# Three weight transposes per head step in place of four, and adding each pair directly behind its mixing

## The chip, the cores and the metric

The kernel runs on one core of a Trainium2 chip. The metric is the device time of one execution in microseconds; the median of repeated runs counts. Engines are named as in the profile: PE is TensorE's matmuls, PEld its weight loads, DVE is VectorE, ACT is ScalarE, POOL is GpSimd and SP is SyncE, which here only starts DMAs.

## What is computed

One pre-norm decoder layer on x of 8 batches x 128 tokens x 256 features, float32: an attention with a compressive memory over two segments of 64 tokens, a cross attention to a latent context, and a mixture of 8 experts with two picked per token. The change touches the first attention and the very end. The reference of the first, cut to its core (16 heads of 128, two segments per batch, the memory starts at zero):

```python
sigma_q = elu(qq) + 1
scores  = qq @ kk.T / sqrt(dk);  masked above the diagonal
att_dot = softmax(scores) @ vv
att_mem = sigma_q @ mem / (sigma_q @ z)
mem_new = mem + sigma_k.T @ (vv - sigma_k @ mem / (sigma_k @ z));  z_new = z + sum(sigma_k)
att     = sigmoid(beta) * att_mem + (1 - sigmoid(beta)) * att_dot
x       = x + att(all heads) @ Wo
```

With two segments the memory that the second segment reads holds the first segment alone, so `att_mem` of the second segment is a weighted sum of the first segment's values, with weights sigma_q sigma_k^T over their row sums. The end of the layer is `out = x + sum over the two picks of share * expert output`.

## The kernel before

`attention_phase` works on two halves of four batches (`HB` = 4, in two pairs, `HP` = 2), and in each half on 16 heads one after the other, so there are 32 head steps. `head_steps` unrolls the first step and the last three of a half and runs twelve in a loop of four at a time. Every engine has a program of its own; they meet at semaphores. Products of float32 that must be exact are split into a high and a low part and done as three products (`split_product`).

TensorE's program of a step (the function `step` under `block.tensor`) is, in order: project queries and keys of the next head (twelve products of 512 columns, six for each), project values of the head after that (twelve products of 256 columns, for one of the two batch pairs), wait for `weights_ready`, transpose the current head's weights (lines 854 to 858), add the causal mask and the scores of the next head (`soft_scores`, line 771 and 776), wait for `wt_ready` and `wt_near_ready`, mix the values (lines 870 to 878), and the linear scores of the next head (`linear_scores`, line 783).

The weights of a batch are three blocks of 64 x 64: the softmax weights of the first ("early") and of the second ("late") segment, and the linear weights of the second segment against the first. VectorE makes them (lines 608 to 612) in `weights`, two batches side by side on the 128 partitions, in three blocks per pair. TensorE transposes them per pair in two instructions: 128 columns (line 856) and the remaining 64 (line 857), into `t_ps` in bank 4. ScalarE copies partitions 0 to 63 of it (`near_weights`, line 418, 512 columns of which 384 matter), VectorE partitions 64 to 127 (line 629, 256 columns). The mixing then has, per batch, one "far" product (second segment's values, partitions 64 to 127, line 871) into bank 7 and one "near" product (first segment's values, partitions 0 to 63, line 875, the early block and the linear block together) into bank 5. ScalarE scales the results with the gate into `att` (`gate_products`, lines 491 and 493), and VectorE adds the memory part (`add_memory`, line 646).

ScalarE's program of a step: the softmax's exponential (line 500), `gate_products` of the step before, the high part of coming weights (lines 408 and 413), the copies of queries and keys out of PSUM (lines 432 and 434), relu and exponential for sigma (lines 436 and 438), `near_weights`, the copy of the values (line 445). VectorE's: row maximum and shift (lines 593 and 595), sums, inverse, weights, `add_memory`, low parts of coming weights (lines 635 and 639), the copy of the transposed weights (line 629), `sigma_of` (line 572).

At the start GpSimd makes the identity matrices, the mask and `mixed_b` (lines 304 to 321); TensorE, after some filler products (line 710), waits for all of them before it transposes x (line 701).

At the end of `expert_phase`, the picked expert rows come back from DRAM: SP starts the gathers, ScalarE scales those of the first pick (line 1703), VectorE mixes them with those of the second pick for all eight batches (line 1820), and then for all eight adds the rows that TensorE summed in PSUM, x among them (lines 1822 to 1825). TensorE's part is in four pairs of batches (lines 1930 to 1938, products at line 1923) that raise `tokens_done`. SP and ScalarE store the batches in turn as they are finished (lines 1557 to 1559 and 1704 to 1706).

## Time and profile before

| | us |
|---|---|
| median of 3 runs (lowest, highest) | 525.9 (524.2, 526.19) |
| profiled execution, device time | 523.24 |
| its span, first to last instruction | 521.2 |
| PE busy | 492.0 (94%) |
| PEld busy | 417.6 (80%) |
| DVE busy | 341.4 (65%) |
| ACT busy | 323.1 (62%) |
| POOL busy | 161.2 (31%) |

All times of rows are from the one profiled execution, counted from its first instruction. A row of the timeline gives start, length, engine, line, operation and tiles; rows of the same kind that follow each other are merged (x16 is sixteen instructions), and a bracket gives the idle time of the engine ahead of it and what ended it. A float32 product of TensorE is recorded as two passes, each with a weight load (LDWEIGHTS) and a MATMUL, a transpose or a product of a split part (fp32r) as one; the length of a MATMUL is modelled to the end of its drain, so products that follow each other closely overlap in the record, and the distance of their starts says what one costs. The head steps lie between about 20 and 271 us, the expert tiles between about 396 and 510 us.

### The profile page before, as it was taken

The page shows a single profiled execution, that of the slowest core. Times are in us where ns is not written, and L with a number is a line of the kernel's source. Part 1 is how long each engine was busy: PE and PEld are TensorE (multiplying, and loading weights), DVE is VectorE, ACT ScalarE, POOL GpSimd, SP SyncE. Part 2 cuts the span into 40 slices and gives each one's busy share as a digit, 9 for nine tenths or more (in the row PEclk, how much of TensorE's full clock was granted, in tenths as well). Part 3 has the DMA queues.
Part 4 walks back from the last instruction along what each step waited for, and adds up shares of the span by engine and source line. Part 5 has one row for each costly group of instructions (what it writes and reads, how often), then busy time and mean ns, then how long its engine had stood idle before and what let it go on. Part 6 is the DMA issues. An engine that isn't in the chain of part 4 may idle for free. (4 is left out here: it accounts for less than half of the span.)

```text
span 521.2 us, 11986 instructions
## 1 busy us (share of the span) xinstructions
PE 492.0 (94%) x4219; PEld 417.6 (80%) x4228; DVE 341.4 (65%) x735; ACT 323.1 (62%) x770; POOL 161.2 (31%) x186
## 2 busy tenths in 40 slices
PE   8999999999999999999999999999739999999996
PEld 4888888888898888888869977777537888888884
DVE  5777766667654666667639567678575676676675
ACT  4877777778525777777675168899413445445453
POOL 5630000012100000000000087999813476666310
PEclk9999999999999999999999999999959999999999
DMA  9711211121010121211000044343044656555546
GB/s 263 232 49 37 59 60 60 60 62 42 22 39 7 57 62 60 60 46 34 1 1 2 0 127 158 123 135 110 2 161 128 178 179 156 159 176 158 150 149 202
DMA packets 25124, 49.12 MB, mean 94 GB/s; under 512 B 3057, under 2 KB 12290, under 8 KB 25090
## 3 DMA queue, kind: packets, MB, share of 16 engines
q1 hardware_dynamic: 21602, 41.71, 26.1%
q0 software_dynamic: 2304, 6.04, 3.8%
q10 hardware_dynamic: 1184, 0.92, 0.6%
q8 instruction: 21, 0.34, 0.3%
q14 instruction: 13, 0.11, 0.1%
HBM read 42.48 MB, written 6.17 MB: 93 GB/s over the span
## 5 line engine op out<-in xcount | busy, mean ns | idle before, releaser
L1025 POOL MEMSET x_v_pad<- 128x1024 f32 x1 | 1.0, 952 | 167.5 <-POOLq L262 167.5
L629 DVE COPY a_weights_t<-psum 64x256 f32<-64x256 f32 x32 | 13.7, 428 | 59.2 <-PE psum L857 59.1
L717 PE MATMUL psum<-a_xt_hi,a_qk_hi 128*128 128x512 f32 x124 | 52.1, 420 | 0.0
L1100 ACT ACTIVATE x_probs<-psum,x_neg_max 128x128 f32<-128x128 f32 x128 | 45.8, 400 | 6.1 <-DVE x_neg_max L1158 6.1
L717 PE MATMUL psum<-a_xt_hi,a_qk_lo 128*128 128x512 f32 x124 | 48.6, 392 | 0.0
L717 PE MATMUL psum<-a_xt_lo,a_qk_hi 128*128 128x512 f32 x124 | 48.4, 391 | 0.0
L1680 ACT ACTIVATE e_inner_hi<-psum 128x512 fp32r<-128x512 f32 x23 | 13.8, 598 | 54.1 <-PE psum L1876 54.1
L1865 PE MATMUL psum<-expert_w_hi,e_x_hi 128*128 x92 | 38.5, 419 | 1.2 <-ACT e_x_hi L1660 1.2
L1797 DVE TENSOR_TENSOR e_inner_lo<-psum,e_inner_hi 128x512 fp32r<-128x512 f32 x23 | 15.9, 692 | 34.8 <-ACT e_inner_hi L1680 34.8
L871 PE MATMUL psum<-a_weights_t,a_v 64*128 64x64 f32 x256 | 34.9, 276 | 3.8 <-issue 2.6
L871 PEld LDWEIGHTS psum<-a_weights_t,a_v 64*128 64x128 f32 x256 | 31.0, 187 | 7.4 <-issue 5.0
L875 PE MATMUL psum<-a_weights_t,a_v 64*128 64x128 f32 x256 | 36.9, 284 | 0.0
L717 PE MATMUL psum<-a_wv_hi,a_xt_hi 128*128 128x256 f32 x128 | 36.2, 283 | 0.5 <-DVE x_sb L664 0.5
L1866 PE MATMUL psum<-expert_w_lo,e_x_hi 128*128 x92 | 36.3, 395 | 0.0
L1869 PE MATMUL psum<-expert_w_hi,e_x_lo 128*128 x92 | 36.3, 395 | 0.0
L717 PE MATMUL psum<-a_wv_hi,a_xt_lo 128*128 128x256 f32 x128 | 36.2, 283 | 0.0
L717 PE MATMUL psum<-a_wv_lo,a_xt_hi 128*128 128x256 f32 x128 | 36.2, 283 | 0.0
L500 ACT ACTIVATE a_probs<-a_shifted 128x256 f32<-128x256 f32 x32 | 13.4, 418 | 36.1 <-DVE a_shifted L595 36.1
L1061 POOL TENSOR_TENSOR expert_w_lo<-x_xn_t,expert_w_hi 128x1024 fp32r<-128x1024 f32 x14 | 33.0, 2361 | 1.1
L1581 POOL DMA_INDIRECT picks_dram<-x_wout,e_pick_row x21 | 21.0, 1002 | 36.7 <-DVE x_wout L1806 32.7
L802 PE MATMUL psum<-a_wo_hi,a_att_hi 128*128 128x256 f32 x128 | 31.1, 283 | 0.5 <-DVE a_att_hi L656 0.5
L386 POOL TENSOR_TENSOR a_wo_lo<-x_k_t,a_wo_hi 128x1024 fp32r<-128x1024 f32 x2 | 5.2, 2606 | 84.1 <-ACT a_wo_hi L473 84.1
(266 smaller groups left out, 1563.0 us busy)
## 6 DMA issues: line engine op xcount, KB each, us to landing
x_k_t<-in_expert_wo SPq DMA_DIRECT2D x23, 512.0 KB, 3.8
a_qk_raw<-in_wqk SPq DMA_DIRECT2D x32, 256.0 KB, 2.6
x_xn_t<-in_expert_w SPq DMA_DIRECT2D x14, 512.0 KB, 3.8
a_wv_raw<-in_wv SPq DMA_DIRECT2D x17, 256.0 KB, 2.8
xn_dram<-xn SPq DMA_DIRECT2D x2, 1024.0 KB
x_sb<-in_x SPq DMA_DIRECT2D x2, 512.0 KB, 4.7
x_k_t<-in_wo SPq DMA_DIRECT2D x1, 1024.0 KB, 10.4
x_v<-in_wo SPq DMA_DIRECT2D x1, 1024.0 KB, 12.9
```

The costliest lines, as they stand in the source:

```text
L717: last = pe.matmul(out, pick_l(left[a], k), pick_r(right[b], k), start=start and n == 0, stop=n == 3 * KD - 1, skip_group_check=not start)
L802: pe.matmul(o_ps[b % 2], hi[:, i, :], wo_hi[:, i, :], start=i == 0, stop=False)
L871: far = pe.matmul(far_ps[:, b, :], v_sb[SEG:P, s.slot, b, cols], weights_t[SEG:P, b // 2, late_place(b), :], start=True, stop=True)
L875: near = pe.matmul(near_ps[:, b, :, :], v_sb[0:SEG, s.slot, b, cols], weights_t[0:SEG, b // 2, both, :], start=True, stop=True)
L1061: pool.tensor_tensor(c.expert_w_lo[:, cols], raw_piece(n), c.expert_w_hi[:, cols], ALU.subtract).then_inc(w_split, 1)
L1100: last = act.activation(probs[:, ch, place, :], s_ps[ch][:, place, :], ACT.Exp, bias=neg_max[:, ch, place:place + 1], accum_out=sums[:, b ...
L1581: pool.indirect_dma_start(out=picks_dram, out_offset=bass.IndirectOffsetOnAxis(ap=pick_row[:, tile:tile + 1], axis=0), in_=y_rows[:, slot, ...
L1680: act.activation(inner_hi[:, slot, :, :], t_ps, ACT.Copy).then_inc(t_ready, 1)
L1797: dve.tensor_tensor(inner_lo[:, slot, :, :], t_ps, inner_hi[:, slot, :, :], ALU.subtract).then_inc(t_lo_ready, 1)
L1865: pe.matmul(h_ps[slot][i], x_hi[:, slot, k, :], c.expert_w_hi[:, cols], start=k == 0, stop=False)
L1866: pe.matmul(h_ps[slot][i], x_hi[:, slot, k, :], c.expert_w_lo[:, cols], start=False, stop=False)
L1869: last = pe.matmul(h_ps[slot][i], x_lo[:, slot, k, :], c.expert_w_hi[:, cols], start=False, stop=k == KD - 1)
```

## The change

In batches 2 and 3 of each half the two segments change places: x is transposed with a permuting matrix (`turned`, made by GpSimd at the start) in place of the identity, so that queries, keys and values of these batches come out with the second segment first. The late segment's values of batches 2 and 3 then lie on partitions 0 to 63 and the early ones on 64 to 127. With that the weights of all four batches fit three square blocks (`weights` is laid out as block, pair, column), and TensorE transposes them in three instructions of 128 x 128 per step. ScalarE's copy of the transposed weights takes 384 columns in place of 512, VectorE's 384 in place of 256. The mixing of batches 2 and 3 uses the partition halves the other way round; near and far sums of one pair lie in banks 5 and 6, those of the other in 6 and 5; values are projected into bank 7. Queries and keys are copied to places that leave gaps of 64 columns, so that the blocks that sigma reads keep an even distance; the mask and `mixed_b` lie in the gaps.

At the end VectorE works pair by pair: mixing of two batches, then the PSUM rows added to these two. SP stores three of the pairs in one DMA each; the last pair is stored as two batches, by SP and ScalarE.

The core of the diff:

```diff
-    weights = sb("a_weights", [P, HP, 3, SEG], F32)
-    weights_t = sb("a_weights_t", [P, HP, 4, SEG], F32)
+    weights = sb("a_weights", [P, 2, 3, SEG], F32)
+    soft_weights = weights[:, :, 1:3, :].rearrange("p g j t -> p j g t")
+    lin_weights = weights[:, :, 0, :]
+    weights_t = sb("a_weights_t", [P, 6, SEG], F32)
+    near_of = [c.bank[i][:, 0:4 * SEG].rearrange("p (g b s) -> p b g s", g=2, b=2) for i in (5, 6)]
+    far_of = [c.bank[i][:, 4 * SEG:6 * SEG].rearrange("p (b s) -> p b s", b=2) for i in (6, 5)]
+    v_ps, second_v_ps = (c.bank[i].rearrange("p (b n) -> p b n", b=2) for i in (7, 6))
...
+    def near_rows(b):
+        return slice(0, SEG) if b < HP else slice(SEG, P)
+    def far_rows(b):
+        return slice(SEG, P) if b < HP else slice(0, SEG)
+    def late_block(b):
+        return 2 * (b // 2) + 1 - b % 2
+    def near_blocks(b):
+        late, early = late_block(b), 4 + b % 2
+        return slice(late, early + 1, early - late)
...
+            pool.memset(turned[:, :], 0.0).then_inc(ident_zeroed, 1)
+            for first in (0, SEG):
+                half = turned[:, first:first + SEG]
+                pool.affine_select(out=half, in_=half, compare_op=ALU.not_equal, fill=1.0, base=first - SEG,
+                                   pattern=[[-1, SEG]], channel_multiplier=1).then_inc(turned_made, 1)
...
-                act.activation(weights_t[0:SEG, :, :, :], t_ps[0:SEG, :, :, :], ACT.Copy).then_inc(wt_near_ready, 1)
+                act.activation(weights_t[0:SEG, :, :], t_ps[0:SEG, :, :], ACT.Copy).then_inc(wt_near_ready, 1)
-                act.activation(qk[:, 0:TOK], q_ps[:, :], ACT.Copy).then_inc(qk_ready, 1)
+                act.activation(q_out, in_pairs(q_ps), ACT.Copy).then_inc(qk_ready, 1)
                 act.wait_ge(near_done, n + 1)
-                act.activation(att_of(h, 0), near_ps[:, :, 1, :], ACT.Copy, scale=gate[:, 1, bass.ds(h, 1)]).then_inc(att_ready, 1)
                 act.wait_ge(far_done, n + 1)
-                act.activation(att_of(h, 1), far_ps, ACT.Copy, scale=gate[:, 1, bass.ds(h, 1)]).then_inc(att_ready, 1)
+                act.activation(in_batch_pairs(att_of(h, 0)), early_ps, ACT.Copy, scale=gate[:, 1, bass.ds(h, 1)]).then_inc(att_ready, 1)
+                act.activation(in_batch_pairs(att_of(h, 1)), far_ps, ACT.Copy, scale=gate[:, 1, bass.ds(h, 1)]).then_inc(att_ready, 1)
...
-                dve.tensor_copy(weights_t[SEG:P, :, 0:2, :], t_ps[SEG:P, :, 0:2, :]).then_inc(wt_ready, 1)
+                dve.tensor_copy(weights_t[SEG:P, :, :], t_ps[SEG:P, :, :]).then_inc(wt_ready, 1)
...
+                    order = c.ident if b < HP else turned
+            pe.wait_ge(turned_made, 2)
             transpose_x(0)
-                for j in range(HP):
-                    flat = weights[:, j, :, :].rearrange("p g t -> p (g t)")
-                    pe.transpose(t_ps[:, j, 0:2, :].rearrange("p g s -> p (g s)"), flat[:, 0:2 * SEG], c.ident[:, :])
-                    last = pe.transpose(t_ps[0:SEG, j, 2:4, :].rearrange("p g s -> p (g s)"), flat[:, 2 * SEG:3 * SEG], c.ident[:, :])
+                flat = weights[:, :, :, :].rearrange("p g j t -> p (g j t)")
+                for n in range(3):
+                    last = pe.transpose(t_ps[:, 2 * n:2 * n + 2, :].rearrange("p g s -> p (g s)"), flat[:, n * P:(n + 1) * P], c.ident[:, :])
                 for b in range(HB):
-                    far = pe.matmul(far_ps[:, b, :], v_sb[SEG:P, s.slot, b, cols], weights_t[SEG:P, b // 2, late_place(b), :],
+                    rows = far_rows(b)
+                    far = pe.matmul(far_of[b // 2][:, b % 2, :], v_sb[rows, s.slot, b, cols], weights_t[rows, late_block(b), :],
                                     start=True, stop=True)
-                    near = pe.matmul(near_ps[:, b, :, :], v_sb[0:SEG, s.slot, b, cols], weights_t[0:SEG, b // 2, both, :],
+                    rows = near_rows(b)
+                    near = pe.matmul(near_of[b // 2][:, b % 2, :, :], v_sb[rows, s.slot, b, cols], weights_t[rows, near_blocks(b), :],
                                      start=True, stop=True)
...
+            for n in range(0, B - 2, 2):
+                b = TOKEN_ORDER[n]
+                sp.wait_ge(finished, n + 2)
+                sp.dma_start(out[b:b + 2].rearrange("b s d -> s b d"), c.x_sb[:, b:b + 2, :]).then_inc(out_stored, 16)
+            sp.wait_ge(finished, B - 1)
+            sp.dma_start(out[TOKEN_ORDER[B - 2]], c.x_sb[:, TOKEN_ORDER[B - 2], :]).then_inc(out_stored, 16)
...
-            for b in TOKEN_ORDER:
-                dve.wait_ge(gathered[1][b // 2], 16)
...
-            for n, b in enumerate(TOKEN_ORDER):
...
+            for first in range(0, B, 2):
+                pair = list(enumerate(TOKEN_ORDER))[first:first + 2]
+                dve.wait_ge(gathered[1][pair[0][1] // 2], 16)
+                for n, b in pair:
+                    dve.wait_ge(scaled, n + 1)
+                    dve.scalar_tensor_tensor(out=picked[1][:, b, :], in0=picked[1][:, b, :], scalar=share[:, 1, b:b + 1],
+                                             in1=picked[0][:, b, :], op0=ALU.mult, op1=ALU.add).then_inc(mixed, 1)
+                dve.wait_ge(tokens_done, first + 2)
+                for n, b in pair:
+                    dve.wait_ge(mixed, n + 1)
+                    dve.tensor_tensor(c.x_sb[:, b, :], picked[1][:, b, :], late_ps[b], ALU.add).then_inc(finished, 1)
```

## Rows read from the trace of the kernel before

**Rows 1.** Twelve head steps: length; busy PE, PEld, DVE, ACT, POOL; PEclk; DMA; GB/s.
```profile
38.31:124.03 85.72, 85.08 (x830) 72.91 (x829) 57.01 (x138) 65.79 (x129) 4.35 (x2) 1.00 0.18 56
```

**Rows 2.** Groups by line: operation, shapes, count, busy us, mean ns, idle before.
```profile
L418 ACT ACTIVATE a_weights_t<-psum 64x512 f32<-64x512 f32 x32 | 18.8, 589 | 0.2 <-PE psum L857 0.2
L1660 ACT ACTIVATE e_x_hi<-psum 128x256 fp32r<-128x256 f32 x23 | 8.7, 380 | 11.9 <-PE psum L1855 11.9
L629 DVE COPY a_weights_t<-psum 64x256 f32<-64x256 f32 x32 | 13.7, 428 | 59.2 <-PE psum L857 59.1
...
L1186 DVE COPY x_probs_t<-psum 128x512 f32<-128x512 f32 x16 | 11.0, 690 | 7.5 <-PE psum L1315 7.5
...
L717 PE MATMUL psum<-a_xt_hi,a_qk_lo 128*128 128x512 f32 x124 | 48.6, 392 | 0.0
L717 PE MATMUL psum<-a_wv_hi,a_xt_lo 128*128 128x256 f32 x128 | 36.2, 283 | 0.0
```

**Rows 3.** Timeline of one head step, TensorE: start us, length us, engine, line.
```profile
184.03 0.27 PE L856 MATMUL psum<-ident,a_weights 128*128 128x128 f32 x1
184.14 0.27 PE L857 MATMUL psum<-ident,a_weights 128*64 128x128 f32 x1
...
184.45 0.55 PEld L776 LDWEIGHTS psum<-a_qk 128*64 128x64 f32 x16 [0.21 <-issue]
...
185.11 0.18 PEld L871 LDWEIGHTS psum<-a_weights_t,a_v 64*128 64x128 f32 x1
185.14 0.18 PEld L875 LDWEIGHTS psum<-a_weights_t,a_v 64*128 64x128 f32 x1
185.22 0.19 PEld L871 LDWEIGHTS psum<-a_weights_t,a_v 64*128 64x128 f32 x1
...
186.23 0.45 PE L783 MATMUL psum<-a_sigma 128*64 128x65 f32 x8
```

**Rows 4.** The same step's timeline, ScalarE and VectorE.
```profile
183.87 0.63 ACT L438 ACTIVATE a_exp_neg<-a_relu_neg 128x512 f32<-128x512 f32 x1
184.45 0.59 ACT L418 ACTIVATE a_weights_t<-psum 64x512 f32<-64x512 f32 x1
184.45 0.43 DVE L629 COPY a_weights_t<-psum 64x256 f32<-64x256 f32 x1 [1.64 <-PE psum L857]
...
184.91 0.69 DVE L572 SCALAR_TENSOR_TENSOR a_sigma<-a_qk,a_exp_neg 128x512 f32<-128x512 f32 x1
184.94 0.58 ACT L445 ACTIVATE a_v<-psum 128x512 f32<-128x512 f32 x1
```

**Rows 5.** Timeline, two steps in which a copy comes late (the second step first).
```profile
32.51 0.32 PE L871 MATMUL psum<-a_weights_t,a_v 64*128 64x64 f32 x1 [0.51 <-DVE a_weights_t L629]
...
116.95 0.27 PE L857 MATMUL psum<-ident,a_weights 128*64 128x128 f32 x1
...
117.60 0.57 ACT L418 ACTIVATE a_weights_t<-psum 64x512 f32<-64x512 f32 x1
```

**Rows 6.** Timeline of the start, GpSimd's constants and TensorE's first transposes.
```profile
3.06 0.29 POOL L311 TENSOR_SCALAR_AFFINE_SELECT ident<-ident 128x128 f32<-128x128 f32 x1 [0.20 <-POOL a_mixed_b L307]
...
5.84 0.54 POOL L320 TENSOR_SCALAR_AFFINE_SELECT a_mixed_b<-a_mixed_b 128x128 bf16<-128x128 bf16 x1
...
7.91 1.11 PEld L701 LDWEIGHTS psum<-ident,xn 128*128 128x128 f32 x8 [0.80 <-issue]
```

**Rows 7.** Timeline of the end, VectorE, TensorE's last product and the stores.
```profile
510.73 0.88 DVE L1820 SCALAR_TENSOR_TENSOR x_v<-x_v,e_share,x_k_t 128x256 f32<-128x256 f32 x2
...
515.18 0.88 DVE L1820 SCALAR_TENSOR_TENSOR x_v<-x_v,e_share,x_k_t 128x256 f32<-128x256 f32 x2 [0.55 <-ACT x_k_t L1703]
...
515.84 0.28 PE L1923 MATMUL psum<-e_x_lo,e_late_hot 128*128 128x256 f32 x1
515.99 2.73 DVE L1825 TENSOR_TENSOR x_sb<-x_v,psum 128x256 f32<-128x256 f32 x8
...
516.76 2.32 ACTq L1706 DMA_DIRECT2D out<-x_sb  x4
```

More of the change, by code:

```diff
@@ L30 @@
 LN_EPS = 1e-5
-KV_BANKS = (0, 1, 6)
+KV_BANKS = (0, 1, 7)
 MASKED = -3.0e38
@@ L159, in attention_phase @@
     v_sb = sb("a_v", [P, 2, HB, GH * DK], F32)
[L162 removed]
+    qk = sb("a_qk", [P, 23 * SEG], F32)
     relu_neg = sb("a_relu_neg", [P, 2, HB, SEG], F32)
@@ L239, in in_offsets, with in_batch_pairs @@
         return columns.rearrange("p (g c r) -> p g c r", c=H, r=SEG // H)
+    def in_batch_pairs(rows):
+        return rows.rearrange("p (j i) s -> p j i s", i=2)
     def batch_of_att(b):
@@ L571, in sigma_of @@
                 dve.wait_ge(expneg_ready, n + 1)
-                dve.scalar_tensor_tensor(out=sigma[:, :, :, 0:SEG], in0=linear_in, scalar=1.0, in1=exp_neg[:, :, :, :],
+                dve.scalar_tensor_tensor(out=sigma[:, :, :, 0:SEG].rearrange("p a b t -> p (a b) t"), in0=linear_in, scalar=1.0,
+                                         in1=exp_neg[:, :, :, :].rearrange("p a b t -> p (a b) t"),
                                          op0=ALU.add, op1=ALU.max).then_inc(sigma_ready, 1)
@@ L644, in add_memory @@
                 dve.wait_ge(att_ready, n * 2 + 2)
-                out = att_of(h, 1)
-                dve.scalar_tensor_tensor(out=out, in0=near_ps[:, :, 0, :], scalar=gate[:, 0, bass.ds(h, 1)],
+                out = in_batch_pairs(att_of(h, 1))
+                dve.scalar_tensor_tensor(out=out, in0=memory_ps, scalar=gate[:, 0, bass.ds(h, 1)],
                                          in1=out, op0=ALU.mult, op1=ALU.add).then_inc(memory_added, 1)
@@ L1556, in _ @@
                     sp.dma_start(picked[k][:, b:b + 2, :], picks[k, :, b:b + 2, :]).then_inc(gathered[k][b // 2], 16)
-            for n in range(0, B, 2):
-                sp.wait_ge(finished, n + 1)
-                sp.dma_start(out[TOKEN_ORDER[n]], c.x_sb[:, TOKEN_ORDER[n], :]).then_inc(out_stored, 16)
-            sp.wait_ge(out_stored, 16 * B)
+            for n in range(0, B - 2, 2):
[4 more added lines that the diff above has]
+            sp.dma_start(out[TOKEN_ORDER[B - 2]], c.x_sb[:, TOKEN_ORDER[B - 2], :]).then_inc(out_stored, 16)
+            sp.wait_ge(out_stored, 16 * (B // 2 + 1))
         @block.gpsimd
@@ L1703, in _ @@
                 act.activation(picked[0][:, b, :], picked[0][:, b, :], ACT.Copy, scale=share[:, 0, b:b + 1]).then_inc(scaled, 1)
-            for n in range(1, B, 2):
-                act.wait_ge(finished, n + 1)
-                act.dma_start(out[TOKEN_ORDER[n]], c.x_sb[:, TOKEN_ORDER[n], :]).then_inc(out_stored, 16)
+            act.wait_ge(finished, B)
+            act.dma_start(out[TOKEN_ORDER[B - 1]], c.x_sb[:, TOKEN_ORDER[B - 1], :]).then_inc(out_stored, 16)
         @block.vector
```

62 lines of the change are left out of this document (32 added, 30 removed).

## Prediction

> **What bounds the kernel now.** I read the profile page first for the engine that is busy throughout, then the busy time by stretch, then the timeline of one head step, and last the timeline of the two ends of the kernel. In the stretch of twelve steps of the first half TensorE is busy 85.08 of 85.72 us, with the clock granted in full (its 2.4 GHz level) [rows 1]; the other engines have slack there. So a head step costs what TensorE issues in it, plus the places where it waits. The timeline of the step at 184 us shows one such place. The four transposes start 0.11 us apart; the last (started 184.14, 0.27 long) ends at 184.41, and at 184.45 ScalarE and VectorE start to copy the transposed weights out of PSUM [rows 3, 4]. Meanwhile TensorE does the mask product and the 16 passes of the next head's scores [rows 3]. The first weight load of the mixing products comes at 185.11, which is 0.07 us behind the end of ScalarE's copy (184.45 + 0.59) and still 0.11 us behind the end of the score loads (184.45 + 0.55) [rows 3, 4]. So the step is bound by TensorE up to the transposes, and then by ScalarE's copy with a very small margin over TensorE's own work. At the end of the kernel the last chain is different: TensorE's last product starts at 515.84, but VectorE does all eight final adds in one run from 515.99 to 518.72, and the last store follows [rows 7].
>
> **The change, part by part.** *Transposes.* Per head step one of four 128-column transposes goes. They are TensorE work with no gap between them, start to start 0.11 us [rows 3], so this takes 0.11 us from every step in which the mixing is released by the transposes.
>
> *The copies behind them.* ScalarE's copy shrinks from 512 to 384 columns, VectorE's grows from 256 to 384. From PSUM, ScalarE takes 380 ns for 256 and 589 for 512 columns, VectorE 428 and 690 [rows 2]; halfway this gives 485 and 559 ns. VectorE becomes the later one: starting 0.04 us behind the last transpose it ends at +0.60 and the load comes at +0.67, where it now comes at +0.70. ScalarE's copy is also held by its exponential, which runs until 184.50; consecutive ScalarE instructions overlap by about 0.10 us (the copy of the values starts at 184.94, the weights copy ends at 185.04), so it can start at 184.40 and end at 184.89, which in the shortened step is +0.59 [rows 4]. So the copies are worth 0.03 us per step if TensorE's own scores do not bind first, and nothing if they do; I take 0.03. VectorE's sigma, which stands behind its copy, then ends about 0.02 us later (now 185.60), and the linear scores that wait for it start at 186.23 now and 0.1 us earlier then [rows 3, 4]: still about half a microsecond of cover. If that cover went, each 0.1 us there would be 3 us in all.
>
> *Order of the mixing products.* Now every far product uses partitions 64 to 127 and every near one 0 to 63, so the two alternate strictly. Each is recorded as two passes. Loads of one half start 0.11 us apart (185.11, 185.22), those of the two halves 0.03 us apart [rows 3]: the two halves run side by side and the weight load sets the pace. After the change batches 2 and 3 use the halves the other way round, so the far product of batch 2 comes on the half that the near product of batch 1 has just used. If loads go out in program order, that far load waits for its half, and the near load of the other half goes out 0.03 us behind it: the stream slips once per step by the 0.03 us of the stagger. No row shows such a neighbour. The bounds are nothing (the halves catch up independently) and 0.11 us (one whole load lost); a gain is excluded, since the number of loads on each half stays eight. I take 0.03, since the order of the loads seen is strictly alternating.
>
> The Trainium skill states (TensorE: Matmul & The Clock Gate, step 1 of "Step-by-step: what each phase is for") that TensorE can pull a weight load ahead where the row groups do not conflict, while the products stay in program order. By it the sum would lie between the lower bound and my value; the trace agrees as far as the loads at 185.11 and 185.14 overlap [rows 3].
>
> *Steps that are not bound like this.* In four steps (the first, two around the output weights' split, the one before last) ScalarE's chain is late; at 117.60 its copy starts 0.38 us after the transposes' end [rows 5]. There only the shorter copy counts, 0.10 us. In the second step VectorE's copy is late and TensorE waits for it, until 32.51 [rows 5]; there its longer copy costs 0.13 us. In the last step only the transpose counts.
>
> Sum of the loops: 26 steps x (0.11 + 0.03 - 0.03) = 2.86; four x (0.10 - 0.03) = 0.28; one x (-0.13 - 0.03) = -0.16; one x (0.11 - 0.03) = 0.08: **3.1 us** less. With the order at its bounds it is 4.0 (no slip) or 0.5 (0.11 per step).
>
> *Edits at nothing.* The scattered layout of queries and keys (runs of 128 columns), the swapped banks of values and outputs, the shared memory of mask, iota and weights: element counts and engines are as before, and all of it is ScalarE or VectorE work under TensorE. The near and far sums now lie in both banks, so ScalarE's first gate product waits for far as well; behind it stand its next weight split and query copy. The last far product is issued ahead of the last near product, which it waited for already, so the wait adds nothing. At the start GpSimd gets one fill and two selects before TensorE's first transposes, at most 0.30 us each by its nearest row, 0.9 in all; its chain ends at 6.38 now and the transposes start at 7.91, held by other work, so 0.6 us of cover is left [rows 6]. Without it the cost would be those 0.9 us once.
>
> *The end.* VectorE now adds PSUM rows to a pair behind its mixing, where it did four pairs of mixing (first 510.73, last 515.18) and then eight adds of 2.73 us in all [rows 7]. Two mixings occupy it 0.8 us (0.88 less the overlap), two adds 0.66. Placed behind each other from 510.73, with each pair's scaled rows and products as late as now, the mixing of the last pair starts at 515.18 again or up to 0.4 later (if each of the pair's waits costs 0.05), and the last two adds start when TensorE's last product (515.84 + 0.28) is in, at 516.2, or at 516.6. They end at 516.9 to 517.3 in place of 518.72. Stores before the last pair go out singly for two batches and earlier; SP waits for the second batch of each pair, and nothing but the next store is queued behind that. The last pair is still stored by SP and ScalarE, one batch each, as the last store now is [rows 7]. So **1.6 us** goes (1.4 to 1.8). What is late next is TensorE's last product.
>
> In all 3.1 + 1.6 = 4.7 us. The profiled execution took 523.24 us (span 521.2), so it would take 518.5. The median of the runs shown is 525.9, 2.7 above the profiled one; taking 4.7 us from it gives **521.2 us**.
>
> **The rivals.** (1) *The mixing order eats the transposes.* Where batch 2 turns the halves round, a whole load or a drain of 0.11 us is lost per step: loops 0.5, end 1.6, together 2.1 us: 523.8. For it: the loads set the pace there [rows 3], and mixing is on the path. Against: the loads per half stay the same. (2) *Slower: the near product writes two separate runs.* Its 128 output columns become two runs of 64, 128 columns apart, in PSUM. Streaming 256 columns costs 109 ns (392 for 512 against 283 for 256 columns [rows 2]), so 128 cost about 0.055 us, beside 0.11 for the load. Twice as slow would be hidden under the load; that is the point from which it decides. Three times as slow costs 0.055 us on each of 8 passes of 32 steps, 14 us: 525.9 + 14 - 4.7 = 535. For it: no output of a product on this path was split so far. Against: its moving operand already comes in two runs apart for half of the batches, and the loads keep their 0.11 us [rows 3]. The Trainium skill (PSUM — Partial Sum Buffer, "Specifications (TRN2)") says that a non-contiguous access pattern slows matmuls significantly; no run here shows it so far, and it is this rival. (3) *The loop gains as forecast but the end does not*, because the stores' way to DRAM and not VectorE's adds sets it: 3.1 us, 522.8. Against: the last adds stand in the last chain. (4) *The step does not get shorter although a transpose is gone*, because the copies or another chain bind: only the end remains, 524.3. Against: TensorE has no idle beyond the places named [rows 1].
>
> **How the numbers follow.** About 0.5% (2.6 us) is what a measurement here can tell from no change. Forecast (3.5 to 6 us less) 0.63; loop alone 0.08; order eats it 0.15; step does not shorten 0.07; split output 0.07. Of the loop-alone case most lies past 0.5%. Faster 0.75, same 0.18, slower 0.07. The range goes from the most that the bounds allow (4.0 + 1.8 off 525.9 is 520.1, less the scatter of the runs shown, 524.2 to 526.19, hence 518.9) up to the order's worst case with the end's least (525.9 - 0.5 - 1.4 = 524.0, with scatter 524.4).
>
> **What would show it.** The twelve steps of the first half 1.3 us shorter together (85.72 now); the first mixing load 0.67 us behind the last transpose, released by VectorE; the loads of batch 2 slipping by 0.03 us once; sigma ending before the linear scores want it; TensorE's first transposes unmoved; the last adds starting at TensorE's last product. The forecast is wrong if the mixing stretch grows by over 0.1 us or the step keeps its period.

## The result, and the profile after

The changed kernel takes **517.76 us** (median of 4 runs, 516.19 to 519.73); the kernel before, measured beside it, 525.12 us (4 runs, 524.20 to 526.19). The ratio is 0.987, with a 95% interval of 0.984 to 0.990: some 6.9 us less. The sign is as forecast, the size is not: the forecast of 521.2 us took off 4.7, and the time lies 1.1 us under the lower end of its range.

The profiled executions differ by 4.7 us (518.53 us with a span of 516.8, against 523.24 and 521.2). That this is the forecast's sum is an accident, as the rows below show: the loops gave more than forecast, and x's landing and a stretch behind the loops took that away again.

The busy time of the same twelve head steps as in [rows 1], the columns as there:

```profile
38.59:122.41 83.82, 83.11 (x818) 71.46 (x817) 58.96 (x138) 63.53 (x129) 4.23 (x2) 1.00 0.18 58
```

The steps are 1.90 us shorter, where 1.3 was forecast, and TensorE is still busy throughout. The two copies, by line (the columns of [rows 2]):

```profile
L677 DVE COPY a_weights_t<-psum 64x384 f32<-64x384 f32 x32 | 17.9, 560 | 51.0 <-PE psum L905 50.9
...
L465 ACT ACTIVATE a_weights_t<-psum 64x384 f32<-64x384 f32 x32 | 15.0, 468 | 0.1
```

VectorE's takes 560 ns (559 was worked out), ScalarE's 468 (485). One step on all engines, the counterpart of [rows 3, 4]:

```profile
181.54 0.49 PE L905 MATMUL psum<-ident,a_weights 128*128 128x128 f32 x3
181.60 0.63 ACT L485 ACTIVATE a_exp_neg<-a_relu_neg 128x512 f32<-128x512 f32 x1
...
182.06 0.56 DVE L677 COPY a_weights_t<-psum 64x384 f32<-64x384 f32 x1 [1.33 <-PE psum L905]
182.06 0.55 PEld L824 LDWEIGHTS psum<-a_qk 128*64 128x64 f32 x16 [0.21 <-issue]
...
182.13 0.47 ACT L465 ACTIVATE a_weights_t<-psum 64x384 f32<-64x384 f32 x1
...
182.66 0.69 DVE L619 SCALAR_TENSOR_TENSOR a_sigma<-a_qk,a_exp_neg 128x512 f32<-128x512 f32 x1
182.68 0.18 PEld L920 LDWEIGHTS psum<-a_weights_t,a_v 64*128 64x128 f32 x1
...
183.01 0.19 PEld L920 LDWEIGHTS psum<-a_weights_t,a_v 64*128 64x128 f32 x1
...
183.03 0.27 PEld L923 LDWEIGHTS psum<-a_weights_t,a_v 64*128 64x128 f32 x2
...
183.14 0.36 PE L923 MATMUL psum<-a_weights_t,a_v 64*128 64x128 f32 x2
183.14 0.19 PEld L920 LDWEIGHTS psum<-a_weights_t,a_v 64*128 64x128 f32 x1
...
183.25 0.33 PE L920 MATMUL psum<-a_weights_t,a_v 64*128 64x64 f32 x2
...
183.48 0.19 PEld L920 LDWEIGHTS psum<-a_weights_t,a_v 64*128 64x128 f32 x1
...
183.76 0.26 PEld L831 LDWEIGHTS psum<-a_sigma 128*64 128x64 f32 x6
```

The three transposes end at 182.03. VectorE's copy ends at 182.62, ScalarE's at 182.60, TensorE's score loads at 182.61; the first mixing load comes at 182.68. It stood 0.70 us behind the last transpose and now stands 0.65 behind it. The second thing to see is at 183.03: two loads of near products (L923) follow each other, the second of them batch 2's, and batch 2's far load (L920) comes only at 183.14, although the program has it first. The loads have changed places, and the products with them: two near ones from 183.14 on, the far one at 183.25. The far loads do slip a little there (0.13 us from 183.01 to 183.14, where they stand 0.11 apart otherwise), but the stretch as a whole doesn't grow: from the first mixing load to the linear scores it takes 1.08 us, against 1.12 before (185.11 to 186.23 in [rows 3]). In both kernels the linear scores start 0.20 us behind the last near product (at 186.23 and 183.76). These are the two products, before and after:

```profile
186.03 0.27 PE L875 MATMUL psum<-a_weights_t,a_v 64*128 64x128 f32 x1
```

```profile
183.56 0.27 PE L923 MATMUL psum<-a_weights_t,a_v 64*128 64x128 f32 x1
```

The last near product came 0.92 us behind the first mixing load and now comes 0.88 behind it.

The end, in place of [rows 7]:

```profile
509.52 0.91 ACT L1754 ACTIVATE x_k_t<-x_k_t,e_share 128x256 f32<-128x256 f32 x2 [1.26 <-DMA x_k_t<-picks_dram]
...
512.42 0.91 ACT L1754 ACTIVATE x_k_t<-x_k_t,e_share 128x256 f32<-128x256 f32 x2 [0.55 <-DMA x_k_t<-picks_dram]
...
513.04 0.88 DVE L1872 SCALAR_TENSOR_TENSOR x_v<-x_v,e_share,x_k_t 128x256 f32<-128x256 f32 x2
513.07 0.28 PE L1975 MATMUL psum<-e_x_lo,e_late_hot 128*128 128x256 f32 x1
...
513.84 0.75 DVE L1877 TENSOR_TENSOR x_sb<-x_v,psum 128x256 f32<-128x256 f32 x2
...
514.62 0.36 ACTq L1756 DMA_DIRECT2D out<-x_sb  x1
```

TensorE's last product ends at 513.35, but the last pair is mixed until 513.92 and added until 514.59. From the end of the last product to the end of the span, which I call **the tail**, it was 521.24 - 516.12 = 5.12 us and is 516.76 - 513.35 = 3.41: 1.71 us less.

So the loops gave 4.76 us (first transpose of the first step to that of the last: 246.16 us before, 241.40 after) and the end 1.71. They would have made 6.5, but x landed 0.4 us later in this execution, and 1.7 us were lost in the cross attention: the last output product ends 4.49 us earlier than before (293.01 for 297.50), the last product of the cross attention 2.78 (373.03 for 375.81). Its stretches (the columns of [rows 1]):

```profile
360.00:366.49 6.49, 2.75 (x18) 1.93 (x16) 4.56 (x11) 4.18 (x20) 6.37 (x7) 1.00 0.00 1
366.49:369.90 3.41, 3.25 (x14) 2.85 (x14) 0.47 (x1) 1.06 (x2) 3.31 (x5) 0.50 0.00 0
369.90:376.73 6.83, 5.92 (x70) 5.27 (x70) 3.70 (x21) 1.50 (x4) 1.77 (x2) 1.00 0.01 2
```

TensorE had been busy 2.75 of 6.49 us; then its clock stood at 0.50, the 1.2 GHz level, for 3.41 us. The profiled execution of before has the full clock in that place:

```profile
366.00:371.00 5.00, 1.95 (x11) 1.26 (x11) 3.97 (x8) 2.72 (x12) 5.00 (x5) 1.00 0.00 0
```

### The profile page after: what moved, and what is told of

The parts are those of the page before. It is cut to its first block and busy times, and to the rows that moved or that the text cites. A ratio compares the mean times of both kernels' runs of the same rounds, so it can differ in the third digit from the quotient of the medians.

```text
span 516.8 us, 11948 instructions
## 1 busy us (share of the span) xinstructions
PE 486.8 (94%) x4187; PEld 414.7 (80%) x4196; DVE 345.4 (67%) x735; ACT 317.1 (61%) x770; POOL 161.3 (31%) x189
## 5 line engine op out<-in xcount | busy, mean ns | idle before, releaser
L677 DVE COPY a_weights_t<-psum 64x384 f32<-64x384 f32 x32 | 17.9, 560 | 51.0 <-PE psum L905 50.9
L920 PE MATMUL psum<-a_weights_t,a_v 64*128 64x64 f32 x256 | 35.8, 270 | 4.0 <-issue 2.8
L920 PEld LDWEIGHTS psum<-a_weights_t,a_v 64*128 64x128 f32 x256 | 31.7, 187 | 6.6 <-issue 3.9
L923 PE MATMUL psum<-a_weights_t,a_v 64*128 64x128 f32 x256 | 36.1, 291 | 0.0
L1148 ACT ACTIVATION_READ_ACCUMULATOR x_probs<-psum,x_neg_max 128x1 f32 x128 | 31.6, 247 | 0.0
```

Source lines behind the costliest of these rows:

```text
L677: dve.tensor_copy(weights_t[SEG:P, :, :], t_ps[SEG:P, :, :]).then_inc(wt_ready, 1)
L920: far = pe.matmul(far_of[b // 2][:, b % 2, :], v_sb[rows, s.slot, b, cols], weights_t[rows, late_block(b), :], start=True, stop=True)
L923: near = pe.matmul(near_of[b // 2][:, b % 2, :, :], v_sb[rows, s.slot, b, cols], weights_t[rows, near_blocks(b), :], start=True, stop=True)
L1148: last = act.activation(probs[:, ch, place, :], s_ps[ch][:, place, :], ACT.Exp, bias=neg_max[:, ch, place:place + 1], accum_out=sums[:, b ...
```

## The experiments

**The two parts alone.** The theory of the loops (transpose, copies and order each by its own size) against the forecast's 3.1 us, and the end against 1.6. The first kernel is the kernel before with the change's end; the second is the changed kernel with the old end.

```diff
 # e1, in the kernel before; e2 the other way round in the changed kernel
-            for n, b in enumerate(TOKEN_ORDER):
-                dve.wait_ge(mixed, n + 1)
-                dve.wait_ge(tokens_done, n // 2 * 2 + 2)
+            for first in range(0, B, 2):
+                pair = list(enumerate(TOKEN_ORDER))[first:first + 2]
...
+                dve.wait_ge(tokens_done, first + 2)
+                for n, b in pair:
+                    dve.wait_ge(mixed, n + 1)
                     dve.tensor_tensor(c.x_sb[:, b, :], picked[1][:, b, :], late_ps[b], ALU.add).then_inc(finished, 1)
```

> The kernel before with the new end alone (VectorE pair by pair, paired stores); the loops are the old ones. Theory: the end is worth what the two profiled executions show between the last expert product and the end of the last add, 1.4 us, and about 0.2 more behind it, so 1.6 us off, and the loops keep a step of 7.09 us. Rival (the stores are the bound): the last add ends 1.4 us earlier but the execution does not, 0 to 0.5 us off.

> The changed kernel with the old end. Theory: a regular step takes 6.91 us as in the changed kernel, all 32 together 4.8 us less than before; the end takes as long as before. By runs about 4.8 us off, so that this and the end alone add up to 6.4. Rival (what the medians show beyond the prediction belongs to the loops): 5.8 us or more off even where the clock of TensorE was granted alike.

The end alone: 523.46 us against 526.75, ratio 0.994 (0.991 to 0.997). The loops alone: 520.28 against 526.75, ratio 0.989 (0.987 to 0.991). The trace of the first keeps the regular step of 7.09 us, the second has 6.92 and 241.48 us from the first transpose to the last step's. So the loops are worth 4.7 us by the trace. The ratios give 5.7 us (4.5 to 6.8) here and 3.4 (2.2 to 4.6) with the added products below (4.4 between the medians of e9 and e10, which both have these products), and 3.2 us (1.7 to 4.6) for the end: too wide to size a term, but the loops are above the forecast's 3.1 in one and the end is not below its 1.6. The step times are the sharper measure: the regular step takes 7.093 or 7.094 us in three profiles of the old loops, and 6.913 to 6.920 in ten of the changed ones. The fourth profile of the old loops, e9's, has 7.127, so a few hundredths between single profiles prove little.

**Half and order of the mixing.** The forecast let the stream slip by 0.03 us where batches 2 and 3 turn the halves round. One kernel leaves all batches on the same halves (and puts the sums back into banks 5 and 6), the other issues near before far for batches 2 and 3, so that the program alternates strictly.

```diff
 # e3
-        return slice(0, SEG) if b < HP else slice(SEG, P)
+        return slice(0, SEG)
...
 # e4
+                    if b < HP:
                         far = pe.matmul(far_of[b // 2][:, b % 2, :], v_sb[rows, s.slot, b, cols],
...
+                    else:
+                        rows = near_rows(b)
+                        near = pe.matmul(near_of[b // 2][:, b % 2, :, :], v_sb[rows, s.slot, b, cols],
...
```

> The changed kernel with all far products on partitions 64 to 127 and all near ones on 0 to 63, as before (near sums in bank 5, far sums in bank 6); batches 2 and 3 of each half then mix the wrong segment's values. Theory (the turned halves gain, because the half whose loads run ahead takes the near product of batch 2 early): from the first mixing load to the first linear load 1.12 us as before in place of 1.08, a step of 6.95. Rival (the gain comes from the sums lying in two banks or in split runs, not from the halves): 1.12 and 6.95 too only if those matter; here banks and halves both go back but the split runs stay. The prediction's own reading (the turn costs 0.03): 1.05 and 6.88.

> The changed kernel with the near product issued ahead of the far one in batches 2 and 3, so that the two halves of the partitions alternate strictly in program order. If program order decides (the prediction's reading), the slip at batch 2 goes: first mixing load to first linear load 1.05 us or less, a step of 6.88 or less. If the loads are drawn ahead independently of the order on the other half, 1.08 and 6.91 as in the changed kernel, to within 0.01.

With near first, the regular step is 6.920 us and the mixing 1.086, as in the loops alone (6.920 and 1.086). The order written in the program is worth nothing; TensorE had already put the load that was free ahead. That is what the Trainium skill states (TensorE: Matmul & The Clock Gate, step 1 of "Step-by-step: what each phase is for") about loads that are pulled ahead where the row groups don't conflict; the trace agrees with it at 183.03 to 183.14. The same place says that the products themselves stay in program order; here the records have the near product of batch 2, the fifth of its kind in the step, ahead of the fifth far one, which the program has first, and the measurement decides.

With all batches on the same halves the mixing takes 1.109 us, 0.024 more. What decides is the stagger, the time by which the first near load comes behind the first far one (medians of the regular steps). Without the turn the mixing takes 1.121 us at a stagger of 0.036 (before) and 1.109 at 0.024 (e3). With the turn it takes 1.085 at 0.036 (e6, below), at 0.023 (the changed kernel) and at 0.007 (e5, below). In all five the linear scores start 0.200 us behind the last near product. So the turn, which puts the near products of batches 2 and 3 on the half whose loads went out first, takes the stagger out of the mixing.

The step doesn't show it in e3: the linear scores and projections behind the mixing take 4.670 us to the next transpose in place of 4.692, and the step is 6.920 again, in some steps 6.95. So the turned halves cost nothing; whether their gain lasts is not shown, because that last stretch took from 4.670 to 4.712 us in four profiles of the old loops alone. (This execution took 528.28 us because its clock stood at 0.50 for 20.5 us around the end of the loops; only its step times are used.)

**Putting transpose and copies back, one after the other.**

```diff
 # e5, e6
+                pe.transpose(c.bank[4][:, 6 * SEG:8 * SEG], flat[:, 0:P], c.ident[:, :])
                 for n in range(3):
 # e6 besides
...
-act.activation(weights_t[0:SEG, :, :], t_ps[0:SEG, :, :], ACT.Copy)
+act.activation(weights_t[0:SEG, :, :], c.bank[4][0:SEG, :].rearrange("p (n s) -> p n s", s=SEG), ACT.Copy)
-dve.tensor_copy(weights_t[SEG:P, :, :], t_ps[SEG:P, :, :])
+dve.tensor_copy(weights_t[SEG:P, 0:4, :], t_ps[SEG:P, 0:4, :])
```

> The changed kernel with a fourth transpose put back into every head step: it turns the first 128 columns once more, into columns of the same bank that nobody reads, ahead of the three. Copies, mixing and end stay those of the change. If the transpose that went is worth its 0.11 us in TensorE's stream, the stretch of the transposes is 0.60 us again and the regular step takes 6.92 + 0.11 = 7.03 us, so that 0.11 of the 0.174 us that each step gained are its own; the first mixing load stays 0.65 us behind the last transpose. Rival, that its time was free or was hidden by VectorE and ScalarE: the step stays at 6.92 us. By the theory T of the last step less T of the first is 241.4 + 3.2 = 244.6 us.

> As the run with the fourth transpose, and the two copies of turned weights get their old sizes back: ScalarE copies 512 columns of the lower half again, VectorE 256 columns of the upper half. The early block of two batches is mixed with zeros in place of its weights; the work is the same. If the order of the mixing alone gave the rest of the gain, the first mixing load stays 0.65 us behind the last transpose and the step takes 7.03 us. If ScalarE's shorter copy gave 0.05 us, the load stands at 0.70 us again and the step takes 7.07 to 7.08 us, which leaves 0.01 to 0.02 us of the 7.093 to the turned halves and the order of the mixing, where the forecast had a loss of 0.03 us.

The regular step (median over all but the steps 0, 1, 15, 16 and 31), worked out from the timelines:

| kernel | step, us | last transpose to first mixing load | mixing to linear scores | linear scores to next transpose |
| --- | --- | --- | --- | --- |
| before | 7.094 | 0.696 | 1.121 | 4.678 |
| fourth transpose and old copies | 7.073 | 0.697 | 1.085 | 4.692 |
| fourth transpose | 7.014 | 0.653 | 1.085 | 4.677 |
| changed | 6.913 | 0.653 | 1.085 | 4.686 |

Read upwards: the transpose is worth 0.101 us, the copies 0.059, and what is left of the change (order, halves, the layout of queries and keys) 0.021. By columns, the change took 0.110 us off the transposes (what the three columns leave of the step, 0.599 and 0.489), 0.043 off the wait for the first load and 0.036 off the mixing, and lost 0.008 behind it. The 0.021 is less than the 0.034 by which e9's step lies over that of the kernel before with the same loops, so its sign isn't certain. The 0.036 is: the mixing takes 1.121 us in all four profiles of the old loops and 1.085 or 1.086 in all with the turned halves.

The step with the old copies, in the timeline:

```profile
184.19 0.59 ACT L465 ACTIVATE a_weights_t<-psum 64x512 f32<-64x512 f32 x1
184.19 0.55 PEld L825 LDWEIGHTS psum<-a_qk 128*64 128x64 f32 x16 [0.21 <-issue]
184.19 0.43 DVE L678 COPY a_weights_t<-psum 64x256 f32<-64x256 f32 x1 [1.63 <-PE psum L907]
...
184.85 0.18 PEld L922 LDWEIGHTS psum<-a_weights_t,a_v 64*128 64x128 f32 x1
```

ScalarE's 0.59 us hold the load, as in the kernel before. With the fourth transpose and the short copies, ScalarE is done 0.08 us ahead of VectorE, and the load doesn't come any sooner than in the changed kernel:

```profile
183.94 0.48 ACT L465 ACTIVATE a_weights_t<-psum 64x384 f32<-64x384 f32 x1
183.94 0.55 PEld L824 LDWEIGHTS psum<-a_qk 128*64 128x64 f32 x16 [0.21 <-issue]
183.94 0.56 DVE L677 COPY a_weights_t<-psum 64x384 f32<-64x384 f32 x1 [1.43 <-PE psum L906]
...
184.56 0.18 PEld L921 LDWEIGHTS psum<-a_weights_t,a_v 64*128 64x128 f32 x1
```

So VectorE's copy, or TensorE's score loads that end 0.01 us earlier, now hold the load; the two can't be told apart here.

**The clock in the tail of the cross attention.** A fall to 1.2 GHz, 3.4 to 6.8 us long and ahead of the longer one that every profile has, comes between 365 and 381 us in seven of the twelve profiles without added products, and not in that of before. If TensorE's waits there bring it, products that nobody reads should keep it away. They were tried in the changed kernel, on two chips beside the changed kernel alone and on a third with the kernel before, with the loops alone and with the old stores.

```diff
 # e7, e12, e16 in the changed kernel, e9 in the kernel before, e10 with the old end, e11 with the old stores
                 if b == B - 1:
+                    pe.wait_ge(probs_ready, 2 * B - 1)
+                    for _ in range(6):
+                        pe.matmul(c.bank[0][:, :], c.ident_b[:, :], mask[:, :, :], start=True, stop=True)
                     transpose_xn(0)
+                    for _ in range(6):
+                        pe.matmul(c.bank[1][:, :], c.ident_b[:, :], mask[:, :, :], start=True, stop=True)
                     transpose_xn(1)
```

> The changed kernel with twelve products of 512 columns in bf16 on TensorE in the tail of the cross attention, where it waits for GpSimd: six ahead of each of the last two groups of transposes, into banks that are free there. Their results are not read. Theory, that the clock's fall to 1.2 GHz at 365 to 374 us, seen in four of the five profiles but not in that of the kernel before, comes from TensorE's idle time there and costs half its length (3.41 us of it cost 1.7): the granted clock of the profile stays at 1.00 from 360 us to the routing, the time falls by 1 to 2 us against the changed kernel of this call, and its runs lie closer together. Rival, that the clock's fall there has another cause or the products themselves delay the transposes: no change, or 1 to 2 us slower.

> The changed kernel once more, beside the kernel before and the run with the added products on the same chip. If the loops give 4.7 us and the end 1.75 us, as the steps of the traces say, the time is 6 to 7 us under the kernel before (a ratio of 0.987 to 0.989), not the forecast 4.7 us; rival, that the two profiles of 523.24 and 518.53 us are typical: 4.7 us, a ratio of 0.991.

> The kernel before with the same twelve added products in the tail of the cross attention and nothing else. If the clock's fall there comes in most executions of the kernel before too and costs it about 2 us, as it does the changed kernel, the median falls from 526 to 523 to 524 us, with granted clocks of 0.985 or more, and the change itself is worth 523.5 - 516.6 = 7 us also where both run at the full clock there. Rival, that the changed kernel alone has the fall: no gain or a loss of up to 1 us, and then the change would be worth 8 to 9 us less the accident.

> The loops of the change with the end of the kernel before, and the twelve products. By the steps of the traces (4.8 us for the loops, 1.75 us for the end) it lies 4.8 us under the kernel before with the products and 1.7 us over the changed kernel with them: about 518.5 us. By the forecast's own terms (3.1 and 1.6) it would lie 3.1 us under the one.

> The changed kernel with the eight single stores of the kernel before (VectorE's new order stays), and the twelve products. The last add's end to the span's end was 2.53 us with the single stores and 2.18 with the pair stores, so 0.3 us over the changed kernel with the products, 516.9 us: VectorE's order is the larger part of the end. Rival, that fewer stores make the end: 1.4 us or more over, 518 us.

> The changed kernel with the twelve products once more, to stand beside the three others on the same chip: 516.6 us, granted clocks of 0.986 or 0.987 in all runs.

> The changed kernel once more: loops 4.8 us and end 1.7 to 2.5 us under the kernel before of this call, 6.5 to 7.3 us, a ratio of 0.986 to 0.988; by the forecast's terms 4.7 us, 0.991.

> The changed kernel with the twelve added products in the tail of the cross attention, beside the run of the changed kernel alone on the same chip. If TensorE's idle time there brings the fall to 1.2 GHz, it lies 1 to 2 us under that run, as on the first chip (516.62 against 518.75); if the fall is not to be steered in this way, they agree within 0.7 us.

| run | median, us | ratio to the kernel before, beside it |
| --- | --- | --- |
| e7 changed + products | 516.62 | 0.982 (0.980 to 0.985) |
| e8 changed | 518.75 | 0.984 (0.981 to 0.988) |
| e16 changed + products | 517.81 | 0.985 (0.982 to 0.988) |
| e15 changed | 518.19 | 0.986 (0.982 to 0.989) |
| e9 before + products | 524.95 | 1.001 (0.999 to 1.003) |
| e10 loops + products | 520.56 | 0.994 (0.991 to 0.996) |
| e11 old stores + products | 517.61 | 0.988 (0.985 to 0.992) |
| e12 changed + products | 517.69 | 0.988 (0.985 to 0.991) |

The products do reach the clock: the fall comes in none of the six profiles with them, though in two of these (e9, e10) the longer one behind it lasts 17.1 us and not 13.7. Over the whole execution the clock was granted at 0.986 or 0.987 on the first two chips in ten of eleven executions with them and in two of twelve without; on the third, in five of twelve (e11 and e12). Same stretch, without them (e8) and with them (e7):

```profile
360.00:366.50 6.50, 3.13 (x26) 2.12 (x18) 4.98 (x11) 4.55 (x22) 6.38 (x6) 1.00 0.00 1
366.50:370.00 3.50, 2.69 (x13) 2.69 (x14) 0.00 (x0) 0.60 (x1) 3.40 (x4) 0.55 0.00 0
```

```profile
360.00:366.50 6.50, 5.40 (x29) 3.32 (x31) 4.33 (x10) 3.79 (x18) 6.38 (x7) 1.00 0.00 1
366.50:370.00 3.50, 2.89 (x50) 2.48 (x48) 1.24 (x3) 1.19 (x2) 3.40 (x4) 1.00 0.00 0
```

But they don't reach the time beyond doubt: the intervals of e7 and e8 overlap, and on the second chip the two agree within 0.4 us. The kernel before didn't gain from them; on that chip its clock was at 0.985 or more in 11 of 20 executions without them and in 6 of 12 with them, so whether the fall costs it 2 us as well was not tested there. A version that beats the changed kernel is therefore not shown. What these runs do show is the size of the change: by their ratios, five more comparisons of the changed kernel, with and without products, on three chips, lie 6.1 to 9.3 us under the kernel before. None is at 4.7, though the interval of e12 reaches down to it. The old stores (e11) cost nothing that shows: 517.61 against 517.69 us, and in the traces 2.16 us from the last add to the end of the span with eight single stores, 2.18 in the changed kernel. So the end is VectorE's order, and the expected 0.3 us for the stores was wrong.

**What holds the end.** In the profile of before, the chain of waits ends with TensorE's products. In e9, which has the same end, it comes through the rows read back from DRAM (start, length, engine, what):

```profile
510.23 6.91 DMA x_k_t<-picks_dram
517.16 0.52 ACT x_k_t L1708
519.06 0.59 DVEq L1524
519.65 1.65 DVE x_sb L1830 x5
```

The reading takes a different time in each execution. The DMA groups of the last stretch (median us from issue to landing, last column), before and e9:

```profile
x_k_t<-picks_dram SPq DMA_DIRECT2D x4, 256.0 KB, 5.0
```

```profile
x_k_t<-picks_dram SPq DMA_DIRECT2D x4, 256.0 KB, 6.3
```

With the old end the tail follows it: 5.12 us where rows land in 5.0, 5.78 and 5.81 (e10, e2) where they take 5.6 and 5.7, 6.37 (e9) at 6.3. With the new end it is 2.97 to 3.62 in twelve profiles. So two more kernels read the rows early, from the layer's input; they leave out the wait for the experts' results ahead of the reading (it stands behind the stores), and mix rows of the input in place of these results.

```diff
-            for slot in range(2):
-                sp.wait_ge(y_stored[slot], 16 * ((STORED + 1 - slot) // 2))
             for b in READ_ORDER:
                 ...
-                    sp.dma_start(picked[k][:, b:b + 2, :], picks[k, :, b:b + 2, :])
+                    sp.dma_start(picked[k][:, b:b + 2, :], c.x_rows[:, b:b + 2, :])
```

> The kernel before, but SyncE reads the eight pairs of rows for the final mixing from the layer's input instead of the experts' results, without a wait for these; so the values mixed are wrong, bytes and work are the same, and the rows are there early. From the end of TensorE's last product to the end of the span it was 5.1 us in the profile shown and 5.8 to 6.4 in three others with the old end. If late rows hold VectorE's mixing, the mixing is done early, six of the eight adds go beside TensorE's products, and the stretch falls to two adds and a store, 0.66 + 2.53 = 3.2 us. If VectorE's order alone holds it, eight adds still stand behind the last mixing at 2.65 + 2.53 = 5.2 us.

> The same in the changed kernel: rows read early, wrong values. The stretch from the end of TensorE's last product to the end of the span was 3.0 to 3.6 us with the new end. If late rows hold the last pair, it falls to two adds and a store, 0.66 + 2.18 = 2.85 us, and TensorE's last product is the releaser of the last adds; the new end would then be worth only some 0.4 us over the old one. If TensorE's last product is the bound already, as the forecast has it, it stays at 3.0 to 3.4 us.

The kernel before with early rows, VectorE's part of the end:

```profile
510.17 3.29 DVE L1820 SCALAR_TENSOR_TENSOR x_v<-x_v,e_share,x_k_t 128x256 f32<-128x256 f32 x8
513.37 2.06 DVE L1825 TENSOR_TENSOR x_sb<-x_v,psum 128x256 f32<-128x256 f32 x6
515.66 0.75 DVE L1825 TENSOR_TENSOR x_sb<-x_v,psum 128x256 f32<-128x256 f32 x2 [0.23 <-PE psum L1923]
```

All mixing is done in one run, six adds go beside TensorE's products, and only two wait for the last one: the tail is 518.70 - 515.56 = 3.14 us. The changed kernel with early rows has 518.13 - 515.09 = 3.04, some 0.3 us under the mean of the twelve others with the new end. So with rows in time the old end is as good as the new one, by one profile each. The new order is worth some 1.8 to 3 us (old tails of 5.12 to 6.37, new ones of 3.3 in the mean) because rows come late, and the last pair is then mixed and added at once where eight adds used to stand behind the last mixing.

## Why the prediction missed

**The loops, 3.1 us forecast, 4.8 measured: this is the step that failed.** Its transpose term held (0.11; 0.110 by columns, 0.101 by putting it back). Two of its terms did not. The first is the order of the mixing: "I take 0.03" as a loss was wrong in sign, for the mixing got 0.036 us shorter. The reason given there, "a gain is excluded, since the number of loads on each half stays eight", counted the loads of a half and not which half is ahead. The far loads do slip, by 0.02 us, but the linear scores follow the last near product, and the near products of batches 2 and 3 went over to the half that had started first, so that the stagger of 0.036 us left the stretch. The assumption that loads go out in program order fell as well. A row of the kernel before already spoke against it: a product has two passes, so the far loads at 185.11 and 185.22 belong to one product, and the near load at 185.14, which the program has behind both, goes out between them [rows 3]. The second term is the copies, taken at 0.03: the load came 0.65 us behind the last transpose, not 0.67, which is 0.043 (0.059 by putting the copies back). Together 0.066 + 0.013 - 0.008 = 0.07 us per step, over 26 steps 1.8 us, about the 1.7 that are missing. Sigma's cover held: it ends at 183.35, 0.41 us ahead of the linear scores. How much of the mixing's 0.036 the step as a whole keeps stays open, as the e3 step shows.

**The steps that are not regular** came out near their sum, by luck: the terms missed in both directions. The second step is 0.09 us longer (0.16 forecast, its load at +1.48 instead of +1.23). The two steps around the split of the output weights did not gain 0.07 but lost 0.07 and 0.05 (the other two, the first and the one before last, gained 0.21 and 0.14): ScalarE's chain didn't move with TensorE, so its shorter copy ended at +1.16 where it had ended at +0.95. In the trace of such a step the copy follows the exponential without a gap:

```profile
114.93 0.49 PE L905 MATMUL psum<-ident,a_weights 128*128 128x128 f32 x3
...
115.58 0.63 ACT L485 ACTIVATE a_exp_neg<-a_relu_neg 128x512 f32<-128x512 f32 x1
116.11 0.47 ACT L465 ACTIVATE a_weights_t<-psum 64x384 f32<-64x384 f32 x1
```

**The end, 1.6 us forecast, 1.71 between the two profiles.** The size is right by luck, and the path was wrong. "What is late next is TensorE's last product" is not so in the changed kernel: the last pair's mixing ends 0.57 us behind that product, held by the rows. It would be so with the rows in time: in e13 and e14 the last adds end 0.85 and 0.78 us behind TensorE's last product, where the forecast's 516.9 lies 0.8 behind 516.12. The profiled execution of before had the shortest old tail of the four seen (5.12 us, mean of the other three 5.99). Against those, the new tails' 3.3 us save 2.7. With the loops this makes 4.8 + 1.7 = 6.5 or 4.8 + 2.7 = 7.5; the measured 6.9 has an interval of 5.2 to 8.5 us, so the medians don't tell which of the two is typical.

**The base.** Taking the sum off the median, not off the profiled time, had a good reason: the profiled execution of before had no fall of the clock in the cross attention and an early landing of its rows, and both belong to that execution. But 0.8 us of the miss is the base: beside the changed kernel the kernel before took 525.12 us, not 525.9. The range was built on the bounds of the order and of VectorE's waits; the end's dependence on a DMA's landing, and a gain in the order, were not in it. Its lower end of 518.9 doesn't follow from its own numbers either: the lowest run named there lies 1.7 us under the median, and 520.1 less 1.7 is 518.4. The measured 517.76 lies under that too.

**The rivals.** The order that eats the transposes (1) is excluded by the steps. The split output (2) is too: the near products' passes still start 0.11 us apart (183.34, 183.45, 183.56 in the step shown), and their group's mean is 291 ns, where it was 284. The rule of the Trainium skill that it rested on (PSUM — Partial Sum Buffer, "Specifications (TRN2)") did not show at this size, two runs of 64 columns with the pace set by the loads. The loop alone (3) and the step that doesn't shorten (4) are excluded by e1 and e2. The start is as hidden as forecast: TensorE's first step comes at 22.35 us in e4, which has all of GpSimd's additions, and at 22.34 in the kernel before; the 22.7 to 23.1 of other profiles go with x's landing, with 3.05 us from there to the first transposes of x in all of them but e15 and e16 (3.23, for which the record shows no reason).

## What to carry to other kernels

Where a stretch is paced by weight loads on alternating halves of the array, don't price a change of order from the order in the program: look in the trace at which half is ahead and which product the next stretch follows, and let the bounds include a gain. Where two chains end as close together as the last mixing (516.06) and TensorE's last product (516.12) did before [rows 7], ask how the landing of the DMA behind one of them scatters before naming what is late next; one execution shows one landing. And measure the terms of a step by putting them back one at a time: in ten profiles of the changed loops the step agreed to 0.01 us, while totals scattered by several us. Keep the one profile of the old loops that doesn't agree (e9, 0.03 us) as the measure of what a single profile can prove.

## What was not expected of the hardware

TensorE's loads and products changed places with each other against the program (loads at 183.03 and 183.14, products at 183.14 and 183.25), so near-first and far-first programs have the same mixing of 1.086 us. With the turned halves the mixing took 1.085 us whether the second half started 0.007 or 0.036 us late. The same 256 KB reads from DRAM landed in 5.0 to 6.3 us (medians of four profiles with the old end). And twelve added products lifted the granted clock of a 3.5 us stretch from 0.55 to 1.00 without a gain in time that can be told from the scatter.
